# Two score banks, one projection bank and a new hand-written order in the attention part of a two-layer kernel

## The chip, the core and the metric

The kernel runs on one core of a Trainium2 chip. [...] The metric is the device time of one execution in microseconds. The profile is one such execution; its times are counted from its first instruction.

## What is computed

Two layers act on 2048 tokens of 128 features. The change touches the attention of the first one, causal linear attention with random features, 16 heads of 64:

```python
sq = 0.5 * jnp.sum(x * x, axis=-1, keepdims=True)
return jnp.exp(x @ W - sq) * INV_SQRT_NF            # _favor_plus, W: 64 x 128
...
S = S + jnp.einsum('bhd,bhe->bhde', k_t, v_t)       # per token t
z = z + k_t
num = jnp.einsum('bhd,bhde->bhe', q_t, S)
den = jnp.einsum('bhd,bhd->bh', q_t, z) + EPS
```

The layer goes on with x + (num / den) @ Wo, a norm, and a mixture of 32 small experts of which 4 are chosen per token. The second layer (an RWKV block of four sublayers and another mixture of experts) isn't touched.

## The kernel before

Tokens are worked through in four groups of 512 (`G`), two sequences each. Groups 2 and 3 are one hardware loop with group 1 ahead of it and group 4 behind it; `g` is the group. In a group eight passes `p` handle a pair of heads each. All matrices are f32, so the profile shows each matmul as two matrix instructions, one after the other.

The steps of a pass, with the names that the profile's lines stand for:

- `proj(g, p, s)` (PE L399, 128x512): queries (`s` = 0, weights `wq`) and keys (`s` = 1, `wk`) of both heads into banks 0 and 1 (`PROJ[s]`).
- `squares` (ACT L962 and L963: a copy, and the squares) and `copy_odd`, `square_odd` (DVE L1536, L1541) turn such a bank into `stack`, for the even and the odd head. The matmul that reads `stack` waits for the semaphores `stack_even` or `stack_odd`.
- `features(p, s, h)` (PE L415, 128x512), four in a pass, alternate between banks 2 and 3 (`FEAT`); `exps` (ACT L971) writes each through an exponential to `feat`.
- `score(p, i)` (PE L423 with 256 columns and L425 with 128), four in a pass, one for each head of each sequence, all into bank 4 (`SC`); `mask` (DVE L1547) multiplies the bank by the causal mask into `scores`. A score waits until the one before it is masked.
- `attend(p, b)` (PE L436, L437): scores times values for both heads of a sequence into banks 5 and 6 (`AV`), numerators and denominators alike. It waits for `masked`, and for `scaled` of the pass before, since it overwrites those banks.
- `log_sums`, `invert_sums` (ACT L980 twice, L986) invert the denominators; `excess` (DVE L1554), `scale` (L1560), `correct` (L1568) form the normalised result `yt`.
- `project_out(g, p)` (PE L407, 128x512) adds the pair's share of the output in bank 7 (`OUT`).

The pass `p` of PE is written out by hand: it projects pair `p`, scores pair `p-1` between the features of `p`, attends `p-1` twice in a row, and projects out pair `p-2`. Between the last features of a group and the first of the next (the seam) stand the last pair's scores, the eight value matmuls of the next group (`values`, PE L389, in banks 0 and 1, copied to `v_aug` by DVE L1521 and ACT L953), and the first projections. In the first three passes of groups 2 to 4 the router of the group before is worked in: centring and variance (L332, L336), logits (L351), the choice of experts on DVE, and the turned gates (L364). Behind the last group `up` and `down` (L521, L533) begin the experts; `hidden` (DVE L1651) stands between them. Engines take their instructions strictly in the order written, so one that waits holds all behind it.

Of the kernel before, what the change touches and what calls it, by code (L numbers as in the profile page):

```python
# [20 lines left out]
ALU = mybir.AluOpType  # L21
# [3 lines left out]
P = 128  # L25
# [73 lines left out]
def two_blocks(nc, ins, out):  # L99
    with ExitStack() as ctx:  # L100
# [226 lines left out]
        def _(pe):  # L327
# [49 lines left out]
            PROJ, FEAT, SC, AV, OUT = (0, 1), (2, 3), 4, (5, 6), 7  # L377

            def values(g, k, first=False):

                if k == 0:
                    pe.wait_ge(S["ng_ready"], g + 1)
                if k < 2:
                    pe.wait_ge(S["stack_odd"], 16 * g)
                    pe.wait_ge(S["stack_even"], 16 * g)
# [3 lines left out]
                pe.matmul(bank[PROJ[k % 2]][:, :], ng[:, t * P:(t + 1) * P], wv[:, half * G:(half + 1) * G],  # L389
                          start=True, stop=True).then_inc(S["v_done"], 1)  # L390

            def proj(g, p, s, first):
                if p == 0:
                    pe.wait_ge(*evicted(g, 2 * NT - 2 + s, first))
                else:
                    pe.wait_ge(S["stack_odd"], 16 * g + 2 * (p - 1) + s + 1)
                    pe.wait_ge(S["stack_even"], 16 * g + 2 * (p - 1) + s + 1)
                w = wq if s == 0 else wk
                pe.matmul(bank[PROJ[s]][:, :], w[:, p * P:(p + 1) * P], ng[:, :], start=True,  # L399
                          stop=True).then_inc(S["proj_done"], 1)  # L400
# [8 lines left out]

            def attend_group(g, first, final):  # L410
                def features(p, s, h):
                    f = 4 * p + 2 * s + h
                    pe.wait_ge(S["stack_odd" if h else "stack_even"], 16 * g + 2 * p + s + 1)
                    pe.wait_ge(S["feat_exp"], 32 * g + max(f - 1, 0))
                    pe.matmul(bank[FEAT[f % 2]][:, :], wfeat[:, h, :], stack[:, s, h, :], start=True,  # L415
                              stop=True).then_inc(S["feat_done"], 1)

                def score(p, i):
# [6 lines left out]
                    pe.matmul(bank[SC][:, T:T + P], fk[:, b * T + P:(b + 1) * T],  # L425
# [15 lines left out]
                side, ahead = not first, not final  # L441
                for p in range(NP):
                    c, d = p >= 1, p >= 2
                    if first or p > 0:
                        for s in range(2):
                            proj(g, p, s, first)
                    if c:
                        score(p - 1, 0)
                    features(p, 0, 0)
                    if side and p == 0:  # L450
                        project_out(j, NP - 1)
                    if side and p == 2:
                        turn_gates(j, E0, OUT)
                    if c:
                        score(p - 1, 1)
                    features(p, 0, 1)
                    if side and p == 0:
                        pe.wait_ge(S["x1_added"], j + 1)
                        center_group(norm_moe0(j), group(x, j), OUT)
                    if side and p == 1:  # L460
                        logits(j, E0, OUT)
                    if c:
                        score(p - 1, 2)
                    features(p, 1, 0)
                    if c:
                        score(p - 1, 3)
                        attend(p - 1, 0)
                        attend(p - 1, 1)
                    features(p, 1, 1)
                    if d:  # L470
                        project_out(g, p - 2)
                    if side and p == 0:
                        variance_group(norm_moe0(j), SIDE0[0], OUT)
                for i in range(4):
                    if ahead:
                        values(g + 1, i)
                    score(NP - 1, i)
                attend(NP - 1, 0)
                attend(NP - 1, 1)
                project_out(g, NP - 2)  # L480
                if ahead:
                    for k in range(NT, 2 * NT):
                        values(g + 1, k)
                    for s in range(2):
                        proj(g + 1, 0, s, False)

            pe.wait_ge(S["warm_ready"], 1)
            for _ in range(2):
                pe.matmul(bank[PROJ[0]][:, :], WARM[:, 0:P], WARM, start=True, stop=True)
# [26 lines left out]
            pe.wait_ge(S["keys_in"], 16)  # L516
            pe.wait_ge(S["vals_in"], 16)

            def up(g, c, b):
                pe.wait_ge(S["h_done"], 16 * g + max(c - 1, 0))  # L520
                pe.matmul(bank[b][:, :], keys[:, c * P:(c + 1) * P], group(nrm, g),  # L521
                          start=True, stop=True).then_inc(S["up_done"], 1)

            pe.wait_ge(S["feat_exp"], 32 * NG + 32)
            for c in range(2):
                up(1, c, 2 + c)
            project_out(NG, NP - 1)
# [8 lines left out]
            def experts0(g, first):  # L536
                for c in range(C0 + 2):
                    if c < C0 and not (first and c < 2):
                        up(g, c, 2 + c % 2)
                    if c >= 2:  # L540
                        down(g, c - 2, 6)
                    if first:
                        if c == 1:
                            pe.wait_ge(S["x1_added"], NG + 1)
                            center_group(norm_moe0(NG), group(x, NG), SIDE)
                        if c == 3:
                            variance_group(norm_moe0(NG), SIDE0[0], SIDE)
                        if c == 6:
                            logits(NG, E0, SIDE)
                        if c == 12:  # L550
# [330 lines left out]
        def _(act):  # L881
# [64 lines left out]
            PROJ, FEAT, AV, OUT = (0, 1), (2, 3), (5, 6), 7  # L946

            def values(g, k):
# [5 lines left out]
                               bank[PROJ[k % 2]][:, :].rearrange("p (h i e) -> p h i e", h=hv, i=2),  # L954
                               ACT.Identity).then_inc(S["v_evac2"], 1)

            def attend_group(g, side, final):
                def squares(p, s):
# [3 lines left out]
                    act.activation(stack[0:64, s, 0, :], bank[PROJ[s]][0:64, :], ACT.Identity)  # L962
                    act.activation(stack[64:128, s, 0, :], bank[PROJ[s]][0:64, :],  # L963
# [24 lines left out]
                j = g - 1  # L988
                for p in range(NP):
                    squares(p, 0)  # L990
                    squares(p, 1)
                    exps(p, 0)
                    exps(p, 1)
                    if side and p == 0:
                        square_group(norm_moe0(j), SIDE0, OUT)
                    exps(p, 2)
                    if side and p == 1:
                        gate_exp(j, E0)
                    if p >= 1:
                        log_sums(p - 1)  # L1000
                        invert_sums(p - 1)
                    exps(p, 3)
                    if side and p == 0:
                        rstd_group(norm_moe0(j), SIDE0, OUT)
                if not final:
                    values(g + 1, 1)
                    values(g + 1, 3)
# [6 lines left out]
            for k in range(NT, 2 * NT):  # L1014
                values(1, k)
# [384 lines left out]
        def _(dve):  # L1400
# [113 lines left out]
            PROJ, SC, AV, OUT = (0, 1), 4, (5, 6), 7  # L1514

            def values(g, k):
# [5 lines left out]
                                bank[PROJ[k % 2]][:, :].rearrange("p (h i e) -> p h i e", h=hv, i=2)  # L1522
                                ).then_inc(S["v_evac"], 1)
# [5 lines left out]

            def attend_group(g, first, final):  # L1530
                def copy_odd(p, s):
# [4 lines left out]
                    dve.tensor_copy(y, bank[PROJ[s]][64:128, :]).then_inc(S["odd_copied"], 1)  # L1536
# [589 lines left out]
```

## Time and profile before

| | us |
|---|---|
| median of 3 runs | 944.65 |
| lowest, highest | 944.46, 947.78 |
| the profiled execution | 944.19 |
| its span, first to last instruction | 942.4 |
| attention, first projection to the start of the experts' steady run | 20.84 to 455.23 |

A row of the chain of waits says when a piece of the chain began, how long it lasted, and on what. A row of the timeline gives start, length, engine, line, operation, what is written and read, count, and in brackets the engine's idle time before it with what ended it. Lengths of matmul rows in the timeline and in the groups reach to the end of the pipeline; in the chain adjacent matmuls follow without overlap, so there the lengths can be added.

### The profile page before, as it was taken

What the parts mean: (1) busy time and instruction counts of PE and PEld (TensorE: products, weight loads), DVE (VectorE), ACT (ScalarE), POOL (GpSimd) and SP (SyncE); (2) the same over time, 40 slices, a digit from 0 to 9 for tenths busy, and PEclk for the clock granted to TensorE, in tenths of its full rate; (3) what the DMA queues carried; (4) which work ended last, traced back from release to release, by engine and by line L of the source; (5) the groups of instructions that cost most, each with busy time, mean ns of one, the idle gap of its engine ahead of it and who ended that gap; (6) DMA issues with size and microseconds to landing.
All of it is one profiled execution on the core that took longest, in us unless ns stands there. A gap on an engine that the chain in (4) does not pass through costs nothing.

```text
span 942.4 us, 10472 instructions
## 1 busy us (share of the span) xinstructions
PE 912.6 (97%) x2798; PEld 465.4 (49%) x2798; DVE 670.0 (71%) x1153; ACT 521.5 (55%) x858; POOL 93.9 (10%) x86
## 2 busy tenths in 40 slices
PE   9999999999999999997999999999999999999998
PEld 3566646665566556664444444343443443334443
DVE  3566657667676667766544486899999999756665
ACT  5555455554655455552110143989898989884222
POOL 0000000000000000000000011123332323401000
PEclk9999999999999999999899999999999999999999
DMA  9200000000000002100354520000000000043333
GB/s 353 114 0 1 1 1 3 1 0 1 0 3 0 0 0 59 35 1 1 98 145 140 155 67 23 0 1 0 1 0 1 0 1 0 1 91 69 75 83 91
DMA packets 17502, 38.15 MB, mean 40 GB/s; under 512 B 2416, under 2 KB 2672, under 8 KB 16944
## 3 DMA queue, kind: packets, MB, share of 16 engines
q1 hardware_dynamic: 17456, 37.61, 14.3%
q8 instruction: 20, 0.33, 0.1%
q14 instruction: 26, 0.21, 0.1%
HBM read 36.16 MB, written 1.44 MB: 40 GB/s over the span
## 4 chain that ended last, share of the span: by engine, by line
PE 83%; ACT 7%; issue 4%; DVE 3%; POOL 0%; ACTq 0%; DVEq 0%; POOLq 0%
PE bank L415 11%; PE bank L423 7%; PE bank L436 6%; PE bank L533 6%; PE bank L521 5%; PE bank L668 5%; PE bank L399 4%; PE bank L616 4%; PE bank L794 3%; PE bank L776 3%; PE bank L657 3%; PE bank L425 3%; PE bank L437 3%; PE bank L782 3%; PE bank L407 3%
## 5 line engine op out<-in xcount | busy, mean ns | idle before, releaser
L415 PE MATMUL bank<-stack,wfeat 128*128 128x512 f32 x256 | 133.0, 604 | 3.6 <-ACT stack L963 3.2
L971 ACT ACTIVATE feat<-bank 128x512 f32<-128x512 f32 x128 | 75.9, 593 | 69.6 <-PE bank L415 67.9
L1547 DVE TENSOR_TENSOR scores<-bank,consts 128x384 f32<-128x384 f32 x128 | 71.4, 557 | 46.4 <-PE bank L425 45.7
L980 ACT ACTIVATE hr<-bank,vec 64x512 f32<-64x512 f32 x64 | 43.6, 682 | 97.8 <-PE bank L437 96.9
L423 PE MATMUL bank<-feat 128*128 128x256 f32 x256 | 83.6, 408 | 5.7 <-DVE scores L1547 2.2
L1554 DVE SCALAR_TENSOR_TENSOR hr<-bank,hr 64x512 f32<-64x512 f32 x64 | 44.1, 689 | 57.7 <-ACT hr L986 56.6
L423 PEld LDWEIGHTS bank<-feat 128*128 128x128 f32 x256 | 40.3, 188 | 84.7 <-issue 69.0
L436 PE MATMUL bank<-scores,v_aug 128*128 128x256 f32 x256 | 77.7, 385 | 0.0
L1651 DVE SCALAR_TENSOR_TENSOR hh<-bank,gb 128x512 f32<-128x512 f32 x64 | 44.0, 689 | 46.4 <-PE bank L521 45.4
L657 PE MATMUL bank<-wk,wrwkv 128*128 128x512 f32 x128 | 61.6, 602 | 5.3 <-ACT feat L1140 5.0
L521 PE MATMUL bank<-nrm,wmoe 128*128 128x512 f32 (+1 forms) x128 | 65.9, 601 | 0.0
L533 PE MATMUL bank<-hh,wmoe 128*128 128x512 f32 x128 | 64.7, 595 | 0.6 <-DVE hh L1651 0.6
L668 PE MATMUL bank<-feat,wrwkv 128*128 128x512 f32 x128 | 62.7, 593 | 0.0
L1536 DVE COPY stack<-bank 64x512 f32<-64x512 f32 x64 | 44.5, 695 | 19.0 <-PE bank L399 13.3
L1224 ACT ACTIVATE hr<-bank 128x512 f32<-128x512 f32 (+1 forms) x36 | 21.5, 596 | 61.0 <-PE bank L776 61.0
L425 PEld LDWEIGHTS bank<-feat 128*128 128x128 f32 x256 | 48.6, 190 | 6.6
L437 PEld LDWEIGHTS bank<-scores,v_aug 128*128 128x128 f32 x256 | 48.6, 190 | 6.6
L425 PE MATMUL bank<-feat 128*128 128x128 f32 x256 | 49.2, 274 | 0.0
L437 PE MATMUL bank<-scores,v_aug 128*128 128x128 f32 x256 | 49.2, 274 | 0.0
L415 PEld LDWEIGHTS bank<-stack,wfeat 128*128 128x128 f32 x256 | 39.3, 190 | 15.3 <-issue 8.4
L1541 DVE TENSOR_TENSOR stack<-stack 64x512 f32<-64x512 f32 x64 | 44.0, 688 | 2.1
L1560 DVE SCALAR_TENSOR_TENSOR yt<-bank,hr 64x512 f32<-64x512 f32 x64 | 43.8, 685 | 1.0
(191 smaller groups left out, 1678.5 us busy)
## 6 DMA issues: line engine op xcount, KB each, us to landing
gb<-gates SPq DMA_DIRECT2D x96, 256.0 KB, 4.1
wrwkv<-in_wrwkv_dram SPq DMA_DIRECT2D x1, 3328.0 KB, 19.2
wgu<-in_wgu_dram SPq DMA_DIRECT2D x1, 1088.0 KB, 20.8
x<-in_x_dram SPq DMA_DIRECT2D x4, 256.0 KB, 4.5
wmoe<-in_keys_dram SPq DMA_DIRECT2D x1, 1024.0 KB, 9.9
wmoe<-in_vals_dram SPq DMA_DIRECT2D x1, 1024.0 KB, 11.7
out_dram<-x SPq DMA_DIRECT2D x4, 256.0 KB, 6.3
wdn<-in_wdn_dram SPq DMA_DIRECT2D x1, 576.0 KB, 21.7
```

The lines of the kernel that those rows point to most:

```text
L415: pe.matmul(bank[FEAT[f % 2]][:, :], wfeat[:, h, :], stack[:, s, h, :], start=True, stop=True).then_inc(S["feat_done"], 1)
L423: pe.matmul(bank[SC][:, 0:T], fk[:, b * T:b * T + P], fq[:, b * T:(b + 1) * T], start=True, stop=True)
L425: pe.matmul(bank[SC][:, T:T + P], fk[:, b * T + P:(b + 1) * T], fq[:, b * T + P:(b + 1) * T], start=True, stop=True).then_inc(S["score_don ...
L436: pe.matmul(o, v0, sc[:, 0:T], start=True, stop=False)
L437: mm = pe.matmul(o[:, P:T], v1, sc[:, T:T + P], start=False, stop=True)
L521: pe.matmul(bank[b][:, :], keys[:, c * P:(c + 1) * P], group(nrm, g), start=True, stop=True).then_inc(S["up_done"], 1)
L533: pe.matmul(bank[b][:, :], vals[:, c, :], hh[:, c % 3, :], start=(c == 0), stop=(c == C0 - 1)).then_inc(S["down_done"], 1)
L657: pe.matmul(bank[6 + j % 2][:, :], wrwkv[:, n // NG, 4 + j, :], xck, start=True, stop=True).then_inc(S["ck_done"], 1)
L668: mm = pe.matmul(bank[RCV][:, :], wrwkv[:, n // NG, 9 + j, :], ckr[:, j, :], start=(j == 0), stop=(j == FC - 1))
L971: act.activation(feat[:, p % 2, i // 2, i % 2, :], bank[FEAT[i % 2]][:, :], ACT.Exp).then_inc(S["feat_exp"], 1)
L1536: dve.tensor_copy(y, bank[PROJ[s]][64:128, :]).then_inc(S["odd_copied"], 1)
L1547: dve.tensor_tensor(scores[:, i, :], bank[SC][:, 0:3 * P], causal, ALU.mult).then_inc(S["masked"], 1)
```

## The change

PSUM's banks are dealt out anew. Scores alternate between banks 1 and 4, so that a score waits only for the mask of the score two before it. All projections go through bank 0, one by one: a projection waits until ACT and DVE have taken the one before out of it. The next group's values go through the feature banks 2 and 3 (only the first group's still through 0 and 1). The orders of PE, ACT and DVE are rewritten to suit. A new placement puts two expert matmuls (`up`) between the last group's last scores, three `hidden` ahead of its last normalisation, and that group's last `project_out`, add, norm and router three or four expert chunks later than before. The functions' arithmetic is unchanged. The core of the diff:

```diff
-            PROJ, FEAT, SC, AV, OUT = (0, 1), (2, 3), 4, (5, 6), 7
+            PROJ, FEAT, SC, AV, OUT = 0, (2, 3), (1, 4), (5, 6), 7
+            FIRST_V = (0, 1)
...
-            def proj(g, p, s, first):
-                if p == 0:
-                    pe.wait_ge(*evicted(g, 2 * NT - 2 + s, first))
-                else:
-                    pe.wait_ge(S["stack_odd"], 16 * g + 2 * (p - 1) + s + 1)
-                    pe.wait_ge(S["stack_even"], 16 * g + 2 * (p - 1) + s + 1)
+            def proj(g, p, s, first=False):
+                if first and p == 0 and s == 0:
+                    pe.wait_ge(*evicted(g, 2 * NT - 2, True))
+                    pe.wait_ge(*evicted(g, 2 * NT - 1, True))
+                pe.wait_ge(S["odd_copied"], 16 * g + 2 * p + s)
+                pe.wait_ge(S["stack_even"], 16 * g + 2 * p + s)
...
-                    pe.wait_ge(S["masked"], 32 * g + 4 * p + i)
-                    pe.matmul(bank[SC][:, 0:T], fk[:, b * T:b * T + P], fq[:, b * T:(b + 1) * T],
+                    pe.wait_ge(S["masked"], 32 * g + 4 * p + i - 1)
+                    pe.matmul(bank[SC[i % 2]][:, 0:T], fk[:, b * T:b * T + P], fq[:, b * T:(b + 1) * T],
...
+                    score(p - 1, 0)
+                    score(p - 1, 1)
                     features(p, 0, 0)
...
+                    proj(g, p, 1)
+                    features(p, 0, 1)
+                    score(p - 1, 2)
+                    score(p - 1, 3)
...
                     features(p, 1, 0)
...
+                    attend(p - 1, 0)
                     features(p, 1, 1)
...
+                    if p < NP - 1:
+                        proj(g, p + 1, 0)
+                    if p >= 2:
                         project_out(g, p - 2)
...
+                    attend(p - 1, 1)
...
+                    up(1, 0, FEAT[0])
+                score(NP - 1, 2)
...
+                    up(1, 1, FEAT[1])
+                score(NP - 1, 3)
...
                     if first:
-                        if c == 1:
+                        if c == 4:
+                            project_out(NG, NP - 1)
+                        if c == 5:
                             pe.wait_ge(S["x1_added"], NG + 1)
...
                 for p in range(NP):
-                    squares(p, 0)
-                    squares(p, 1)
+                    if p >= 2:
+                        log_sums(p - 2)
+                        invert_sums(p - 2)
                     exps(p, 0)
+                    squares(g, p, 1)
                     exps(p, 1)
...
+                else:
+                    for c in range(3):
+                        hidden(1, c, FEAT[c % 2])
+                normalise(NP - 1)
+                correct(NP - 1)
```

**PE, a pass in the middle of a group, before.** L415 is a feature matmul, L423 with L425 a score, L436 with L437 half an attend, L407 the output projection, L399 the projections.

```order
L423 MATMUL bank<-feat 128x256
L425 MATMUL bank<-feat 128x128
L415 MATMUL bank<-stack,wfeat 128x512
L423 MATMUL bank<-feat 128x256
L425 MATMUL bank<-feat 128x128
L415 MATMUL bank<-stack,wfeat 128x512
L423 MATMUL bank<-feat 128x256
L425 MATMUL bank<-feat 128x128
L415 MATMUL bank<-stack,wfeat 128x512
L423 MATMUL bank<-feat 128x256
L425 MATMUL bank<-feat 128x128
L436 MATMUL bank<-scores,v_aug 128x256
```

**PE, the same pass, now**, its first twelve rows. L430 with L432 is a score, L422 a feature matmul, L443 with L444 half an attend.

```order
L430 MATMUL bank<-feat 128x256
L432 MATMUL bank<-feat 128x128
L430 MATMUL bank<-feat 128x256
L432 MATMUL bank<-feat 128x128
L422 MATMUL bank<-stack,wfeat 128x512
L399 MATMUL bank<-ng,wk 128x512
L422 MATMUL bank<-stack,wfeat 128x512
L430 MATMUL bank<-feat 128x256
L432 MATMUL bank<-feat 128x128
L430 MATMUL bank<-feat 128x256
L432 MATMUL bank<-feat 128x128
L422 MATMUL bank<-stack,wfeat 128x512
```

Scores stood one by one between features; now they stand in pairs, with two features and the key projection between the pairs. The rest of the pass is half an attend step, the last feature, the next pair's query projection, the output projection, and the other attend step.

**DVE, the same pass, before.** L1554 is `excess`, L1536 and L1541 copy and square the odd head, L1547 masks, L1560 is `scale`, L1568 `correct`.

```order
L1554 SCALAR_TENSOR_TENSOR hr<-bank,hr 64x512
L1536 COPY stack<-bank 64x512
L1554 SCALAR_TENSOR_TENSOR hr<-bank,hr 64x512
L1547 TENSOR_TENSOR scores<-bank,consts 128x384
L1541 TENSOR_TENSOR stack<-stack 64x512
L1547 TENSOR_TENSOR scores<-bank,consts 128x384
L1560 SCALAR_TENSOR_TENSOR yt<-bank,hr 64x512
L1547 TENSOR_TENSOR scores<-bank,consts 128x384
L1560 SCALAR_TENSOR_TENSOR yt<-bank,hr 64x512
L1547 TENSOR_TENSOR scores<-bank,consts 128x384
```

**DVE, the same pass, now.** L1585 masks, L1592 is `excess`, L1598 `scale`, L1574 and L1579 copy and square, L1606 is `correct`.

```order
L1585 TENSOR_TENSOR scores<-bank,consts 128x384 x2
L1592 SCALAR_TENSOR_TENSOR hr<-bank,hr 64x512 x2
L1598 SCALAR_TENSOR_TENSOR yt<-bank,hr 64x512 x2
L1574 COPY stack<-bank 64x512
L1579 TENSOR_TENSOR stack<-stack 64x512
L1606 SCALAR_TENSOR_TENSOR yt<-hr,yt 128x512
L1585 TENSOR_TENSOR scores<-bank,consts 128x384 x2
L1574 COPY stack<-bank 64x512
L1579 TENSOR_TENSOR stack<-stack 64x512
```

The whole normalisation stands in one piece between the two pairs of masks.

**PE, the end of the last group, before.** L407 is first pair 6's, then pair 7's output projection; L521 and L533 are the experts' `up` and `down`, L332 the centring.

```order
L437 MATMUL bank<-scores,v_aug 128x128
L407 MATMUL bank<-yt,wo 128x512
L521 MATMUL bank<-nrm,wmoe 128x512 x2
L407 MATMUL bank<-yt,wo 128x512
L332 MATMUL bank<-x,consts 128x512
L521 MATMUL bank<-nrm,wmoe 128x512
L533 MATMUL bank<-hh,wmoe 128x512
```

**PE, the same place, now.** L412 is `up`, L552 `down`.

```order
L444 MATMUL bank<-scores,v_aug 128x128
L407 MATMUL bank<-yt,wo 128x512
L412 MATMUL bank<-nrm,wmoe 128x512
L552 MATMUL bank<-hh,wmoe 128x512
L412 MATMUL bank<-nrm,wmoe 128x512
L552 MATMUL bank<-hh,wmoe 128x512
L412 MATMUL bank<-nrm,wmoe 128x512
L552 MATMUL bank<-hh,wmoe 128x512
L407 MATMUL bank<-yt,wo 128x512
L412 MATMUL bank<-nrm,wmoe 128x512
L552 MATMUL bank<-hh,wmoe 128x512
L332 MATMUL bank<-x,consts 128x512
```

Six expert matmuls now stand between the last two output projections, and two more ahead of the centring.

## Rows read from the trace of the kernel before

**Rows 1.** The page, part 1: busy us, share of span, instructions.
```profile
PE 912.6 (97%) x2798; PEld 465.4 (49%) x2798; DVE 670.0 (71%) x1153; ACT 521.5 (55%) x858; POOL 93.9 (10%) x86
```

**Rows 2.** Chain of waits, 280 to 310 us: start, length, piece.
```profile
291.53 0.43 PE bank L423 x2
291.96 0.22 PE bank L425 x2
292.18 0.98 PE bank L415 x2
293.22 0.67 PE bank L423 x2
...
294.11 0.86 PE bank L415 x2
294.98 0.55 PE bank L423 x2
...
297.38 0.44 PE bank L436 x2
...
301.73 1.72 PE bank L399 x4
303.44 0.43 PE bank L423 x2
```

**Rows 3.** Groups by line of DVE and ACT, 44 to 120 us, columns as in the page.
```profile
L1547 DVE TENSOR_TENSOR scores<-bank,consts 128x384 f32<-128x384 f32 x26 | 14.5, 557 | 8.1 <-PE bank L425 8.0
L1554 DVE SCALAR_TENSOR_TENSOR hr<-bank,hr 64x512 f32<-64x512 f32 x12 | 8.3, 690 | 13.0 <-ACT hr L986 12.8
...
L971 ACT ACTIVATE feat<-bank 128x512 f32<-128x512 f32 x23 | 13.6, 592 | 13.6 <-PE bank L415 13.5
L980 ACT ACTIVATE hr<-bank,vec 64x512 f32<-64x512 f32 x13 | 8.9, 683 | 20.2 <-PE bank L437 20.0
L986 ACT ACTIVATE hr<-hr,vec 128x512 f32<-128x512 f32 x6 | 4.3, 722 | 0.2
```

**Rows 4.** Timeline of PE where groups 2, 3 and 4 begin: first features.
```profile
126.63 1.12 PE L415 MATMUL bank<-stack,wfeat 128*128 128x512 f32 x2 [0.59 <-ACT stack L963]
...
234.29 1.12 PE L415 MATMUL bank<-stack,wfeat 128*128 128x512 f32 x2 [0.58 <-ACT stack L963]
...
341.80 1.12 PE L415 MATMUL bank<-stack,wfeat 128*128 128x512 f32 x2 [0.42 <-ACT stack L963]
```

**Rows 5.** Chain of waits, 120 to 162 us: the router's pieces.
```profile
138.65 0.81 PE bank L351 x8
...
149.52 0.44 PE bank L364 x4
```

**Rows 6.** Timeline where the first group begins.
```profile
20.84 1.08 PE L399 MATMUL bank<-ng,wq 128*128 128x512 f32 x2
21.11 0.60 ACT L953 ACTIVATE v_aug<-bank 128x512 f32<-128x512 f32 x1 [0.42 <-PE bank L389]
...
21.77 1.11 PE L399 MATMUL bank<-ng,wk 128*128 128x512 f32 x2
21.97 0.59 ACT L962 ACTIVATE stack<-bank 64x512 f32<-64x512 f32 x1 [0.26 <-PE bank L399]
...
22.57 0.59 ACT L963 ACTIVATE stack<-bank 64x512 f32<-64x512 f32 x1
```

**Rows 7.** Timeline of PE at the end of the last group.
```profile
433.45 0.70 PE L423 MATMUL bank<-feat 128*128 128x256 f32 x2 [1.00 <-ACT feat L971]
...
447.74 2.08 PE L407 MATMUL bank<-yt,wo 128*128 128x512 f32 x2 [3.21 <-DVE yt L1568]
...
450.60 2.08 PE L332 MATMUL bank<-x,consts 128*128 128x512 f32 x2 [0.78 <-DVE x L1528]
...
455.23 1.02 PE L521 MATMUL bank<-nrm,wmoe 128*128 128x512 f32 x2
```

**Rows 8.** Windows: us, busy by engine (PE, PEld, DVE, ACT, POOL), granted clock, DMA.
```profile
447.74:454.56 6.82, 6.03 (x7) 2.35 (x8) 2.02 (x4) 1.08 (x2) 0.00 (x0) 0.50 0.15 47
```

More of the change, by code:

```diff
@@ L408, in project_out, with up @@
                           stop=(p == NP - 1)).then_inc(S["wo_done"], 1)
+            def up(g, c, b):
+                pe.wait_ge(S["h_done"], 16 * g + max(c - 1, 0))
+                pe.matmul(bank[b][:, :], keys[:, c * P:(c + 1) * P], group(nrm, g),
+                          start=True, stop=True).then_inc(S["up_done"], 1)
             def attend_group(g, first, final):
@@ L414, in features @@
                     pe.wait_ge(S["feat_exp"], 32 * g + max(f - 1, 0))
+                    if f < 2 and not first:
+                        pe.wait_ge(*evicted(g, 2 * NT - 2 + f, False))
                     pe.matmul(bank[FEAT[f % 2]][:, :], wfeat[:, h, :], stack[:, s, h, :], start=True,
@@ L474, in attend_group @@
[L474 to L477, printed above, removed]
+                    attend(p - 1, 1)
+                if ahead:
+                    values(g + 1, 0)
+                score(NP - 1, 0)
+                score(NP - 1, 1)
+                if ahead:
+                    proj(g + 1, 0, 0)
+                    values(g + 1, 1)
+                else:
+                    pe.wait_ge(S["keys_in"], 16)
+                    pe.wait_ge(S["feat_exp"], 32 * NG + 32)
+                    up(1, 0, FEAT[0])
@@ L478, in attend_group @@
+                score(NP - 1, 2)
+                if ahead:
+                    values(g + 1, 2)
+                else:
+                    up(1, 1, FEAT[1])
+                score(NP - 1, 3)
+                if ahead:
+                    values(g + 1, 3)
                 attend(NP - 1, 0)
                 attend(NP - 1, 1)
+                if ahead:
+                    values(g + 1, 4)
+                    values(g + 1, 5)
                 project_out(g, NP - 2)
                 if ahead:
-                    for k in range(NT, 2 * NT):
-                        values(g + 1, k)
@@ L484, in attend_group @@
-                    for s in range(2):
-                        proj(g + 1, 0, s, False)
+                    values(g + 1, 6)
+                    values(g + 1, 7)
             pe.wait_ge(S["warm_ready"], 1)
             for _ in range(2):
-                pe.matmul(bank[PROJ[0]][:, :], WARM[:, 0:P], WARM, start=True, stop=True)
+                pe.matmul(bank[PROJ][:, :], WARM[:, 0:P], WARM, start=True, stop=True)
             pe.wait_ge(S["const_in"], 16)
@@ L513, in _ @@
             attend_group(NG, False, True)
-            pe.wait_ge(S["keys_in"], 16)
             pe.wait_ge(S["vals_in"], 16)
[L519 to L527, printed above, removed]
+            pe.wait_ge(S["masked"], 32 * NG + 32)
             def down(g, c, b):
@@ L1014, in _ @@
             for k in range(NT, 2 * NT):
-                values(1, k)
+                values(1, k, first=True)
             attend_group(1, False, False)
@@ L1676, in experts0 @@
                             norm_group(norm_twice(g - 1), SIDE0, twice)
-                add_experts(g, 6)
+                add_experts(g, SC[1] if first else AV[1])
             def last_hidden(c):
```

223 lines of the change are left out of this document (114 added, 109 removed).

## The prediction

> **What bounds the kernel now.** I read the page's busy times first: TensorE is at 97% of the span, no other engine above 71% [rows 1]. That figure hides the waits, since the modelled length of a matmul overlaps the next one. So I went to the chain of waits of one pass in the middle of a group, where lengths can be added. It runs through PE alone, from 291.53 to 303.44 us, 11.91 us a pass [rows 2]. Where nothing holds PE back, a 512-column step (two matrix instructions) takes 0.86, a score 0.43 + 0.22 = 0.65, half an attend step 0.65 as well, two projections 1.72 [rows 2]. A pass has four features, four scores, four half attends, two projections and one output projection: 7 x 0.86 + 8 x 0.65 = 11.22. The missing 0.69 is seen in the same rows: 0.98 instead of 0.86 for the feature behind the first score, 0.67 and twice 0.55 instead of 0.43 for the second to fourth score [rows 2], and little things. Each of those scores waited for the mask of the one before, and a step that has just waited also gets its second weight load late, about 0.1. So PE is the bound, and what can be won is its waits and nothing else: about 6% of the attention, less at seams.
>
> Whole groups say the same. Group 2 takes 234.29 - 126.63 = 107.66 us, group 3 341.80 - 234.29 = 107.51 [rows 4]. Their work is 32 features, 16 projections, 8 values, 8 output projections, centring and variance, 66 x 0.86 = 56.8; 64 pairs of 0.65, 41.6; router 0.81 + 0.44 [rows 5]; together 99.6. Each loses 8.0 us.
>
> **A pass in the new order.** I laid it out, from its first score at 0. PE, if nothing waits: scores to 1.30, feature to 2.16, key projection to 3.02, feature to 3.88, scores to 5.18, feature to 6.04, attend to 7.34, feature to 8.20, query projection to 9.06, output projection to 9.92, attend to 11.22. A reader of PSUM starts 0.20 after PE goes on (ACT at 21.97, PE's next step at 21.77 [rows 6]).
> ACT: the logarithms wait for the last attend, so 0.20 + 2 x 0.68 + 0.72 = 2.3; exponential 2.36 to 2.95; the key squares 3.22 to 4.40 (two of 0.59 [rows 6]; other lengths [rows 3]). The third feature wants them at 5.18: slack 0.7.
> DVE: masks to 2.06 at 0.56 each; the four steps of the normalisation, 0.69 each [rows 3] (copy, square and correction are of that size too), 2.3 to 5.2. The attend at 6.04 wants them: slack 0.7 with hand-overs. Copy and square of the odd head to 6.6, wanted at 7.34: slack 0.7. Correction to 7.3, wanted at 9.06; masks to 8.5, wanted at 9.92. Query copy and square 9.3 to 10.7, wanted from 12.5 on.
> The second score waits for a mask of the last pass, the third for one that ended at 1.4: both waits are gone, and so is the late load behind them. The two projections are over 5 us apart, so one bank suffices there: the squares of the key projection end at 4.40, the next projection comes at 8.20. All slacks are positive: the pass should take 11.2. Were a step of this cycle 0.7 later than laid out, waits would return.
>
> **Groups 2 and 3.** Of 8.0 us a group I leave 0.5. In the seam the last pair's normalisation (a1 ends 9.5 after the seam begins, + 0.20 + 2.1 for ACT + 5 x 0.69, behind DVE's last value copy) is ready 0.25 after PE has reached the group's last output projection, a late load adds 0.1, and the third feature of the new group meets the squares of its keys about 0.1 late. The rest is covered: value copies by attend steps, squares by the three features and the centring. In passes 1 and 2 DVE also carries the choice of experts; I followed it, and the odd copies and gates still come 0.3 to 0.8 before PE wants them. 2 x 7.5 = 15.0 won. Bounds: 5 a group if each of those thin slacks fails once with its late load, 8 if none of my 0.5 appears.
>
> **Group 1.** From its first projection at 20.84 to 126.63 it takes 105.8 [rows 4, 6]; work 65 x 0.86 + 64 x 0.65 = 97.5, so 8.3 are lost. The new order loses at its start, where one projection bank has no cover. The first projection must wait for the last value copy, which ends at 21.71 [rows 6]: 0.9 later than now. The second must wait for both ACT copies of the first, 0.20 + 1.18 + 0.1 = 1.5 [rows 6]. Then ACT does an exponential ahead of the key squares: 0.20 + 0.59 + 1.18 + 0.1 = 2.1 behind the first feature, of which the second covers 0.86: 1.2. The first feature of pass 1 waits 0.2, and late loads make 0.4. Together 4.2 stay, 4.1 are won. Bounds 2 and 6.
>
> **Group 4 and the end.** From 341.80 to the last pair's first score at 433.45 are 91.65 us [rows 4, 7]; work 55 x 0.86 + 56 x 0.65 + 1.25 = 84.95; lost 6.7, kept 0.5: 6.2 won. From 433.45 to 455.23 are 21.8 [rows 7]; work is four scores, four half attends, and 7 steps of 0.86: 11.2. So 10.6 are lost: each score waits in full for a mask, PE stands 3.2 for the last correction and 0.8 for the add [rows 7], and from 447.74 on the granted clock is 0.50 (1.2 in place of 2.4 GHz) for 6.82 us [rows 8], half of which is about 3.4. Now two expert matmuls lie between the scores, six before the last output projection. What stays: log and inverse for pair 6 end at 2.3, DVE does its four steps with a mask between them to 5.7, and the attend behind reaches PE at 4.5: 1.4 wait. The second attend wants the last mask, 0.5; the third score 0.15, the last output projection 0.1. 2.2 stay, 8.4 are won. Bounds: 5 if the clock falls all the same, 10 without any wait.
> PE did nothing for over 3 us before that fall; with 1.00 us idle before 433.45 the clock stood [rows 7]. The longest wait that I leave is 1.5, nearer to the second. The Trainium skill's page "TensorE: Matmul & The Clock Gate" ("A second HAM failure mode: psum-queue depth-cycling") speaks against the change here: short idle times between groups of matmuls, as a kernel cycles through PSUM's banks, are said to make the clock swing. By that rule the 8.4 would be 5.0, and the start of group 1 with its three short waits would pay as much again; the trace does not bear it out, since the clock stood behind the 1.00 us at 433.45.
> The late router of group 4 costs PE nothing: same steps, and the experts of its group come three groups later. Its gates are stored later by three chunks; SP's queue then holds the third spread of group 2 about 5 us, and by the experts' pace of two steps of 0.86 a chunk it still lands before its `hidden`. Behind 455.23 the work is what it was.
>
> **The sum.** 4.1 + 15.0 + 6.2 + 8.4 = 33.7. The profiled execution took 944.19, so 910.5; the median lies 0.46 above it: 911.
>
> **Rivals.**
> (a) As laid out, 911. All wanted times are from measured lengths, and the same orders of latency hold throughout the trace.
> (b) The covers are too thin. Engines hand over more slowly than I wrote, the slacks of 0.7 in attend and features fail, and half of the 0.69 stays in each of 28 passes: 28 x 0.34 = 9.6 worse, 920. For it: three slacks of the same size in one cycle. Against it: 0.7 is several times the 0.1 to 0.2 that a hand-over takes.
> (c) The clock falls once or twice, at the start of group 1 or at the end. Each fall costs 3.4 [rows 8]: 914 to 918. For it: three waits of 0.9 to 1.5 within 6 us. Against it: [rows 7] at 433.45.
> (d) The new order does not do what it says: the masks' engine, not the mask's place, is what scores wait for, and DVE falls behind wherever the normalisation stands in one piece. Then the passes stay at 11.9 and only the end is won at most: 936 to 944. Against it: DVE's work in a pass is 4 x 0.56 + 9 x 0.69 = 8.4 of 11.2.
> (e) Slower. The single projection bank makes a ring: projection, two ACT copies, exponential, next projection. Where the logarithms that now stand at the head of ACT's pass hold the key squares, the third feature waits every pass, and the next projection behind it. It decides once the squares end more than 0.7 late; to be slower than 944 each of 28 passes would have to lose 33.7 / 28 = 1.2 more, so the squares 1.9 late. Two waits as at the start of group 1 (1.5 and 1.2) in each pass would do it: 28 x 2.7 - 33.7 = +42, 986. The layout speaks against it.
>
> **How the numbers follow.** Chances: (a) 0.74, (b) 0.11, (c) 0.08, (d) 0.04, (e) 0.03. The time is that of (a). Its own bounds are 33.7 with 2 x 0.5 + 1.6 + 1.9 better, 906, and 2 x 2.5 + 2.1 + 3.4 worse, 921; (b) and (c) lie inside. I give 905 to 922. A measurement of this kernel tells about 0.5% from no change, 4.7 us: faster 0.94, same 0.03, slower 0.03.
>
> **What would show it.** In the chain of waits a pass takes 11.2 us and every score 0.43 + 0.22; DVE's masks are no releaser of PE. Groups 2 and 3 take about 100 us each. The first group begins with three waits of 0.9 to 1.5. The granted clock stays at 1.00 through the end of attention, and the last output projection waits hardly. The forecast is wrong if features wait for `stack` or attends for `yt` and `hr` in every pass (b), if a stretch at 0.50 is seen (c), or if projections wait for ACT's copies beyond the start (e).

## The result and the profile after

The changed kernel takes 911.49 us in the median of four runs (911.40 to 913.78), against 944.56 (943.78 to 947.78) of the kernel before: a ratio of 0.9649, with a 95% interval of 0.9623 to 0.9676. The forecast was 911, with a range of 905 to 922. The profiled execution took 911.40, its span is 909.6, against 942.4 before: 32.8 us less. In one of the four executions (913.78) the granted clock averaged 0.996 over the span, against 1.00 in the profiled one, so in that one it fell somewhere.

In the rows PE is TensorE, PEld its weight loads, DVE is VectorE, ACT is ScalarE and POOL is GpSimd. GpSimd reads no PSUM bank in this kernel: its rows name only buffers in SBUF.

The page's busy times and the granted clock, of the kernel after, answer to [rows 1] and [rows 8]:

```profile
PE 888.3 (98%) x2798; PEld 470.0 (52%) x2798; DVE 667.7 (73%) x1153; ACT 525.9 (58%) x858; POOL 94.1 (10%) x86
...
PEclk9999999999999999999999999999999999999999
```

The instructions on PE are the same 2798, and its share rose by one point only. As before, that share tells little. The digit 8 that the clock's row had in its twentieth slice is gone. The windows view of the end of attention (columns as in [rows 8]) shows the clock at full rate:

```profile
400.00:430.00 30.00, 28.59 (x100) 16.60 (x99) 20.37 (x32) 9.54 (x15) 0.00 (x0) 1.00 0.18 50
```

**A pass in the middle of a group**, in the chain of waits from 280 to 310 us of the kernel after (start, length, piece), to be laid beside [rows 2]:

```profile
287.06 0.43 PE bank L430 x2
287.49 0.22 PE bank L432 x2
287.71 0.43 PE bank L430 x2
...
288.37 0.86 PE bank L422 x2
289.23 0.86 PE bank L399 x2
290.08 0.86 PE bank L422 x2
290.94 0.43 PE bank L430 x2
...
293.11 0.43 PE bank L443 x2
...
296.14 0.86 PE bank L407 x2
...
298.30 0.43 PE bank L430 x2
```

Every score is 0.43 + 0.22, every 512-column step 0.86; the pieces 0.98, 0.67 and 0.55 of [rows 2] don't occur. From one pass's first score to the next are 298.30 - 287.06 = 11.24 us, where 11.91 were before.

**Who held PE**, in the waits view of PE from 20 to 425 us (engine and line, releaser: total us, times, longest). This is the whole list:

```profile
PE bank L399 <- ACT stack L985: 1.4, 1, 1.4
PE bank L443 <- DVE yt L1598: 1.2, 1, 1.2
PE bank L399 <- ACT v_aug L975: 1.1, 1, 1.1
PE bank L422 <- ACT stack L985: 0.9, 1, 0.9
PE bank L407 <- DVE yt L1606: 0.5, 1, 0.5
```

VectorE's mask (L1585) releases PE nowhere. Three of the five stand at the start of the first group, one at the end of the last.

**The groups.** The timeline of PE where groups 2, 3 and 4 begin, to be laid beside [rows 4]:

```profile
122.28 1.02 PE L422 MATMUL bank<-stack,wfeat 128*128 128x512 f32 x2
123.78 1.12 PE L407 MATMUL bank<-yt,wo 128*128 128x512 f32 x2 [0.48 <-DVE yt L1606]
...
222.93 1.02 PE L422 MATMUL bank<-stack,wfeat 128*128 128x512 f32 x2
224.00 1.13 PE L407 MATMUL bank<-yt,wo 128*128 128x512 f32 x2
...
323.21 1.02 PE L422 MATMUL bank<-stack,wfeat 128*128 128x512 f32 x2
324.28 1.13 PE L407 MATMUL bank<-yt,wo 128*128 128x512 f32 x2
```

From a group's first feature to its L407 are 1.07 us in groups 3 and 4 (0.86 of work, 0.21 of wait) and 1.50 in group 2 (0.64 of wait, 0.48 of it in the profile's count). Two more rows of the timeline, of ScalarE, show that group 2's feature did begin at 122.28: its exponential starts 0.20 after 122.28 + 0.86, just as in group 3.

```profile
123.34 0.60 ACT L993 ACTIVATE feat<-bank 128x512 f32<-128x512 f32 x1 [1.06 <-PE bank L422]
...
223.99 0.60 ACT L993 ACTIVATE feat<-bank 128x512 f32<-128x512 f32 x1 [1.12 <-PE bank L422]
```

What came late is `yt`. VectorE's last value copy of that seam begins 0.63 after PE has gone on from the matmul that it copies (at 118.85); in the next seam it is 0.20 (219.50). From the copy to `yt` VectorE's steps follow each other without a gap in both.

```profile
119.48 0.69 DVE L1550 COPY v_aug<-bank 128x512 f32<-128x512 f32 x1 [0.53 <-PE bank L389]
...
219.70 0.69 DVE L1550 COPY v_aug<-bank 128x512 f32<-128x512 f32 x1 [0.17 <-PE bank L389]
```

The traces of all the runs below that have the new order show this wait of 0.47 or 0.48 before the same L407. Why the copy starts 0.43 late there stays open. Group 2 lasts 100.65 us (107.66 before), group 3 100.28 (107.51).

**The first group's start**, timeline of PE, beside [rows 6]:

```profile
14.36 6.07 PE L389 MATMUL bank<-wv,ng 128*128 128x512 f32 x12
21.47 1.10 PE L399 MATMUL bank<-ng,wq 128*128 128x512 f32 x2 [1.05 <-ACT v_aug L975]
23.95 1.10 PE L399 MATMUL bank<-ng,wk 128*128 128x512 f32 x2 [1.37 <-ACT stack L985]
...
27.66 1.98 PE L422 MATMUL bank<-stack,wfeat 128*128 128x512 f32 x4 [0.90 <-ACT stack L985]
...
31.79 1.12 PE L422 MATMUL bank<-stack,wfeat 128*128 128x512 f32 x2
```

The same value matmuls began at 14.94 before:

```profile
14.94 5.64 PE L389 MATMUL bank<-wv,ng 128*128 128x512 f32 x11
```

So this execution was 0.58 us ahead before it came to anything that the change touches; where a start of group 1 is compared below, I take 20.84 - 0.58 = 20.26 for the time at which the old order would have begun it. This head start is scatter: over the ten traces of this study these value matmuls begin between 14.21 and 15.01.

**The end of the last group**, timeline of PE, beside [rows 7]:

```profile
408.74 0.60 PE L430 MATMUL bank<-feat 128*128 128x256 f32 x2
...
414.65 0.67 PE L443 MATMUL bank<-scores,v_aug 128*128 128x256 f32 x2 [1.23 <-DVE yt L1598]
...
423.97 1.12 PE L407 MATMUL bank<-yt,wo 128*128 128x512 f32 x2
...
427.51 1.02 PE L412 MATMUL bank<-nrm,wmoe 128*128 128x512 f32 x2
```

At 427.51 PE has done ten expert steps, `up` and `down` together; before, at 455.23, it had done four, and all else was the same. Six steps of 0.86 earlier, at 422.35, both kernels stand at the same amount of work: 13.6 us behind the last pair's first score, 21.8 before.

### The profile page after: what moved, and what is told of

It is laid out like the page before. It is cut to its first block, busy times and chain, and to the rows that moved or that the text cites. A ratio compares the mean times of both kernels' runs of the same rounds, so it can differ in the third digit from the quotient of the medians.

```text
span 909.6 us, 10466 instructions
## 1 busy us (share of the span) xinstructions
PE 888.3 (98%) x2798; PEld 470.0 (52%) x2798; DVE 667.7 (73%) x1153; ACT 525.9 (58%) x858; POOL 94.1 (10%) x86
## 4 chain that ended last, share of the span: by engine, by line
PE 87%; ACT 5%; issue 3%; DVE 3%; POOL 0%; DVEq 0%; ACTq 0%; POOLq 0%
PE bank L422 12%; PE bank L443 6%; PE bank L430 6%; PE bank L399 6%; PE bank L552 6%; PE bank L412 6%; PE bank L689 5%; PE bank L637 4%; PE bank L815 3%; PE bank L797 3%; PE bank L444 3%; PE bank L432 3%; PE bank L678 3%; PE bank L407 3%; PE bank L803 3%
## 5 line engine op out<-in xcount | busy, mean ns | idle before, releaser
L422 PE MATMUL bank<-stack,wfeat 128*128 128x512 f32 x256 | 130.6, 595 | 0.9 <-ACT stack L985 0.9
L1585 DVE TENSOR_TENSOR scores<-bank,consts 128x384 f32<-128x384 f32 x128 | 68.3, 554 | 34.8 <-PE bank L432 30.7
L1574 DVE COPY stack<-bank 64x512 f32<-64x512 f32 x64 | 44.3, 692 | 46.3 <-PE bank L399 40.7
L443 PE MATMUL bank<-scores,v_aug 128*128 128x256 f32 x256 | 76.5, 380 | 1.4 <-DVE yt L1598 1.2
L430 PE MATMUL bank<-feat 128*128 128x256 f32 x256 | 76.5, 381 | 0.0
L552 PE MATMUL bank<-hh,wmoe 128*128 128x512 f32 x128 | 64.7, 594 | 0.6 <-DVE hh L1564 0.6
L412 PE MATMUL bank<-nrm,wmoe 128*128 128x512 f32 (+1 forms) x128 | 65.2, 593 | 0.0
L443 PEld LDWEIGHTS bank<-scores,v_aug 128*128 128x128 f32 x256 | 43.4, 191 | 29.9 <-issue 28.1
L422 PEld LDWEIGHTS bank<-stack,wfeat 128*128 128x128 f32 x256 | 41.9, 191 | 22.7 <-issue 19.5
L430 PEld LDWEIGHTS bank<-feat 128*128 128x128 f32 x256 | 42.0, 191 | 21.0 <-issue 20.3
L432 PEld LDWEIGHTS bank<-feat 128*128 128x128 f32 x256 | 48.6, 190 | 6.6
L444 PEld LDWEIGHTS bank<-scores,v_aug 128*128 128x128 f32 x256 | 48.6, 190 | 6.6
L1592 DVE SCALAR_TENSOR_TENSOR hr<-bank,hr 64x512 f32<-64x512 f32 x64 | 44.0, 688 | 9.5 <-ACT hr L1008 8.7
L432 PE MATMUL bank<-feat 128*128 128x128 f32 x256 | 49.2, 274 | 0.0
L444 PE MATMUL bank<-scores,v_aug 128*128 128x128 f32 x256 | 49.2, 274 | 0.0
L984 ACT ACTIVATE stack<-bank 64x512 f32<-64x512 f32 x64 | 37.8, 590 | 14.9 <-PE bank L399 14.5
## 6 DMA issues: line engine op xcount, KB each, us to landing
wmoe<-in_vals_dram SPq DMA_DIRECT2D x1, 1024.0 KB, 11.8
wdn<-in_wdn_dram SPq DMA_DIRECT2D x1, 576.0 KB, 21.8
```

Of the source, the lines that this page charges most:

```text
L430: pe.matmul(bank[SC[i % 2]][:, 0:T], fk[:, b * T:b * T + P], fq[:, b * T:(b + 1) * T], start=True, stop=True)
L432: pe.matmul(bank[SC[i % 2]][:, T:T + P], fk[:, b * T + P:(b + 1) * T], fq[:, b * T + P:(b + 1) * T], start=True, stop=True).then_inc(S["sc ...
L443: pe.matmul(o, v0, sc[:, 0:T], start=True, stop=False)
L444: mm = pe.matmul(o[:, P:T], v1, sc[:, T:T + P], start=False, stop=True)
L552: pe.matmul(bank[b][:, :], vals[:, c, :], hh[:, c % 3, :], start=(c == 0), stop=(c == C0 - 1)).then_inc(S["down_done"], 1)
L1585: dve.tensor_tensor(scores[:, i, :], bank[SC[i % 2]][:, 0:3 * P], causal, ALU.mult).then_inc(S["masked"], 1)
```

## The experiments

The theory: PE's own work is the bound. What was won is PE's waits: for masks, which the second score bank takes away; at seams and at the end, which the order fills; and the half clock, which followed one long stand. ScalarE and VectorE are covered with some 0.7 us to spare (only ScalarE's cover is tested below). The rivals: the order does it and not the bank; the end's gain isn't the stand's; the projection bank makes a tight ring with ScalarE.

### One score bank in the new order

```diff
-            PROJ, FEAT, SC, AV, OUT = 0, (2, 3), (1, 4), (5, 6), 7
+            PROJ, FEAT, SC, AV, OUT = 0, (2, 3), (4, 4), (5, 6), 7
...
-                    pe.wait_ge(S["masked"], 32 * g + 4 * p + i - 1)
+                    pe.wait_ge(S["masked"], 32 * g + 4 * p + i)
...
-                    if side and p == 2:
-                        copy_gates(j, E0, OUT)
                     mask(p - 1, 2)
+                    if side and p == 2:
+                        copy_gates(j, E0, OUT)
```

> The new order with all scores in bank 4: each score waits for the mask just before it. Two things differ from the changed kernel: that wait, and the copy of the gates, which stands behind the third mask of pass 2 (ahead of it the engines would wait for each other). Theory (the second score bank is what lets PE run through): in a pass the second score waits for the first mask, 0.9 us with its late load; the fourth waits for the third mask, which VectorE reaches only behind the whole normalisation, copy, square and correction, at 8.5 us of the pass instead of 5.5, 3.1 us. A pass takes 15.3 instead of 11.25, the kernel about 1025 us. Rival (it is the order, pairs spread over the pass, that frees PE, and one bank would do): a pass stays under 11.9, the kernel under 930.

Measured: 1070.2 us, ratio 1.1325 (1.1276 to 1.1375). A pass takes 17.1 us (its first feature starts at 255.26, the next pass's at 272.39). The timeline of PE in one of them, and the windows view of two stretches of it:

```profile
261.63 0.67 PE L430 MATMUL bank<-feat 128*128 128x256 f32 x2 [2.98 <-DVE scores L1585]
262.14 0.47 PE L432 MATMUL bank<-feat 128*128 128x128 f32 x2
262.40 1.92 PE L422 MATMUL bank<-stack,wfeat 128*128 128x512 f32 x2
```

```profile
262.40:265.60 3.20, 3.20 (x9) 1.99 (x8) 0.56 (x1) 0.60 (x1) 0.00 (x0) 0.50 0.00 0
265.80:279.30 13.50, 9.78 (x39) 6.25 (x38) 7.79 (x12) 6.23 (x10) 0.61 (x1) 1.00 0.00 1
```

The two waits came as expected: 0.91 before the second score and 3.15 before the fourth, measured from the end of PE's work before them, each with a late load of 0.08, 4.2 together. What the expectation lacked is the clock. In this pass it is at 0.50 for 3.4 us behind the stand of 3.15 us (2.98 in the profile's count) and costs 1.7 more: 11.2 + 4.2 + 1.7 = 17.1.

Over the whole attention the granted clock falls 23 times, for 82 us in all, which cost about 40 of the 159 us that the span grew by; the waits are the rest. The length of the one stand ahead does not decide it: of the 23 stands of 2.98 the first had no fall behind it, and one fall came behind a wait of 2.07, where a wait of 2.06 in the group before had none (rows of the timeline, then windows):

```profile
52.27 0.67 PE L430 MATMUL bank<-feat 128*128 128x256 f32 x2 [2.98 <-DVE scores L1585]
...
326.56 0.67 PE L430 MATMUL bank<-feat 128*128 128x256 f32 x2 [2.07 <-DVE scores L1585]
```

```profile
52.27:58.27 6.00, 6.00 (x23) 3.88 (x24) 1.71 (x3) 2.37 (x4) 0.00 (x0) 1.00 0.00 1
327.40:330.60 3.20, 3.20 (x5) 1.35 (x5) 2.89 (x5) 0.60 (x1) 0.00 (x0) 0.50 0.00 0
```

So the new order lives by the second bank; with one it is far worse than the old one, which was spaced for one bank. VectorE's normalisation in one piece, harmless in the changed kernel, is then what the fourth score waits for.

### Scores one by one, as before, with two banks

```diff
                     score(p - 1, 0)
-                    score(p - 1, 1)
                     features(p, 0, 0)
+                    score(p - 1, 1)
                     proj(g, p, 1)
                     features(p, 0, 1)
                     score(p - 1, 2)
-                    score(p - 1, 3)
...
                     features(p, 1, 0)
+                    score(p - 1, 3)
                     attend(p - 1, 0)
```

> Two score banks as in the changed kernel, but PE takes the scores one by one between the features, as before: score 0, feature, score 1, key projection, feature, score 2, feature, score 3, attend. Theory (a score waits for the mask two before it, so the spacing matters little; what is left is thin cover on VectorE, whose normalisation starts 0.6 us later, and on ScalarE, whose key squares end 4.4 us into the pass when the third feature is due at 4.5): a pass takes 11.3 to 11.4, the kernel 912 to 916. Rival (the pairs are needed): late loads and waits come back at each single score, a pass of 11.7 to 11.9, the kernel 924 to 930.

Measured: 913.93 us (913.51 to 914.28), ratio 0.9671 (0.9638 to 0.9703). In the chain of waits from 280 to 303 us one feature of a pass is longer, and every score is whole:

```profile
...
293.35 0.43 PE bank L430 x2
294.00 0.97 PE bank L422 x2
294.96 0.43 PE bank L430 x2
```

The 0.11 is the third feature's late load: the key squares just about reach it. A pass takes 11.35 in groups 2 and 3, 11.28 in the others. With two banks and the rest of the new order, the old spacing of the scores gives nearly the whole gain; pairing the scores is worth 0.1 a pass, 2.4 us in all, by the cover that it gives ScalarE and not by the scores.

### The kernel before with the new end alone

```diff
                     score(NP - 1, i)
+                    if final and i < 2:
+                        up(1, i, FEAT[i])
...
+                else:
+                    for c in range(3):
+                        hidden(1, c, 2 + c % 2)
                 for h in range(2):
                     excess(NP - 1, h)
...
-            for c in range(2):
-                up(1, c, 2 + c)
-            project_out(NG, NP - 1)
...
+                        if c == 4:
+                            project_out(NG, NP - 1)
+                        if c == 5:
                             pe.wait_ge(S["x1_added"], NG + 1)
```

(with the router and the add of the last group where the changed kernel has them)

> The kernel before with the new end alone: two expert up-matmuls between the last group's last scores, three hidden steps ahead of its last normalisation, its last output projection at the fifth expert chunk, add, norm and router later. Theory (the end is worth 8 to 9 us by itself: 1.7 of score waits, the 3.2 us stand and what follows it, and 3.4 of the half clock that came behind it): 935 to 937 us, and the granted clock stays at 1.00 through the end. Rival (the clock falls for another reason than the 3.2 us stand): 939 to 940, with a stretch at 0.50 behind the end of attention.

Measured: 934.69 us (934.60 to 934.84), ratio 0.9891 (0.9858 to 0.9925); 9.5 us less than the 944.19 of before beside it. The two traces differ by 9.5 as well; 0.58 of it is head start, so the end gave 8.9, as expected. The last output projection no longer stands behind an idle PE, and the clock holds (timeline of PE, then windows):

```profile
447.37 1.12 PE L407 MATMUL bank<-yt,wo 128*128 128x512 f32 x2
```

```profile
430.00:460.00 30.00, 28.22 (x85) 14.34 (x85) 17.24 (x28) 7.06 (x11) 2.04 (x5) 1.00 0.27 70
```

So the end stands by itself: it needs neither the second score bank nor the new passes. It also bears on the clock: the old kernel's mean granted clock was 0.991 to 0.996 in all seven executions run beside this one, and 1.00 in all four of this kernel, from which the stand of 3.21 us, two score waits and the 0.78 for the add are gone. Which of those waits mattered was not separated. In e1 most stands of 2.98 went with a fall, but not all, and one wait of 2.07 did; behind waits up to 1.5 no trace here shows one in the attention.

### Two projection banks at the first group's start

```diff
-                if first and p == 0 and s == 0:
-                    pe.wait_ge(*evicted(g, 2 * NT - 2, True))
-                    pe.wait_ge(*evicted(g, 2 * NT - 1, True))
-                pe.wait_ge(S["odd_copied"], 16 * g + 2 * p + s)
-                pe.wait_ge(S["stack_even"], 16 * g + 2 * p + s)
+                if first and p == 0:
+                    pe.wait_ge(*evicted(g, 2 * NT - 2 + s, True))
+                else:
+                    pe.wait_ge(S["odd_copied"], 16 * g + 2 * p + s)
+                    pe.wait_ge(S["stack_even"], 16 * g + 2 * p + s)
...
                 if not side:
                     squares(g, 0, 0)
+                    squares(g, 0, 1, 1)
```

(PE, ACT and DVE take bank 1 for that one projection)

> The changed kernel, with the first group's first key projection in bank 1, which no score uses yet, and ScalarE taking it ahead of the first exponential. Theory (the three waits at the start, 1.1, 1.5 and 1.1 us, come from the single projection bank and that exponential alone): the first feature of pass 1 of group 1 starts at 29.2 to 29.6 us instead of 31.8, and all after it shifts: 909.0 us. Rival (those waits hide another one, of features for exponentials or for VectorE's squares): less than 1 us is won, 910.5 or more.

Measured: 908.42 us (908.01 to 910.77), ratio 0.9621 (0.9585 to 0.9656), where 909.0 was expected; run again beside the next one 908.63 (907.91 to 908.78). The timeline of PE:

```profile
20.33 1.08 PE L399 MATMUL bank<-ng,wq 128*128 128x512 f32 x2
...
22.69 3.88 PE L422 MATMUL bank<-stack,wfeat 128*128 128x512 f32 x8 [0.33 <-ACT stack L985]
...
28.71 1.13 PE L422 MATMUL bank<-stack,wfeat 128*128 128x512 f32 x2
```

The feature that stood at 31.79 stands at 28.71, 3.1 us earlier, and the span is 3.1 shorter (906.5 against 909.6). From the first projection to it are 8.38 us, as in the kernel before (8.46, 20.84 to 29.30). The feature came 0.5 to 0.9 before the time that I had named: 0.5 of it is the head start, which this execution has too and which I had not taken off. The forecast's account of the start holds, and the loss there was avoidable.

### A third expert matmul at the end

To the kernel of e4, in the last group, on PE and, in the last four lines, on VectorE (the output projection, add, norm and logits follow one chunk later):

```diff
                 if ahead:
                     values(g + 1, 3)
+                else:
+                    pe.wait_ge(S["stack_even"], 16 * NG + 16)
+                    pe.wait_ge(S["odd_copied"], 16 * NG + 16)
+                    pe.matmul(bank[PROJ][:, :], keys[:, 2 * P:3 * P], group(nrm, 1),
+                              start=True, stop=True).then_inc(S["up_done"], 1)
                 attend(NP - 1, 0)
...
-                    for c in range(3):
-                        hidden(1, c, FEAT[c % 2])
+                    for c in range(4):
+                        hidden(1, c, PROJ if c == 2 else FEAT[c % 2])
```

> The start of e4, and at the end of the last group a third up-matmul into the idle projection bank, right ahead of the attend step that waits 1.4 us; a fourth hidden step ahead of the last normalisation, and the last output projection, add, norm and logits one chunk later. Theory (0.86 of that 1.4 us can be filled, since the wait is for VectorE's scaling and not for PE's own work): 1.0 us less than e4, 907.4. Rival (the chain on VectorE from the last attend to the last correction sets the end, and the fourth hidden step lengthens it by 0.8): no gain, the wait moves to the last output projection.

> The kernel of e4 once more, on the same chip as e5, for the comparison of the two: 908.4 as there by either theory.

Measured on one chip: 908.06 us (907.41 to 908.18) with it, ratio 0.9618 (0.9604 to 0.9631), and 908.63 without. The two timelines of PE at the attend step, with the third matmul (L508) and, below, without:

```profile
410.77 1.02 PE L508 MATMUL bank<-nrm,wmoe 128*128 128x512 f32 x2
412.17 0.67 PE L443 MATMUL bank<-scores,v_aug 128*128 128x256 f32 x2 [0.37 <-DVE yt L1605]
```

```profile
412.02 0.67 PE L443 MATMUL bank<-scores,v_aug 128*128 128x256 f32 x2 [1.23 <-DVE yt L1600]
```

The wait shrank by the 0.86 that was put into it, and the last output projection did not wait longer, as the rival had it. The spans differ by 0.7, although the trace with it began its value matmuls 0.14 later (15.01 against 14.87): 0.84 gained, as much as was filled. The medians differ by 0.57, with ranges that overlap: the traces show the gain, the times are on its side but don't prove it. This is the fastest kernel of the study.

### ScalarE loaded by one and by three copies a pass

```diff
                     exps(p, 0)
+                    if p >= 2:
+                        for _ in range(3):
+                            act.activation(rs[:, _ * G:_ * G + G], consts[:, 0:G], ACT.Identity)
                     squares(g, p, 1)
```

(`range(1)` in the first of them)

> The changed kernel with one more ScalarE instruction of 0.59 us (a copy that nobody reads) in each pass from the third on, 24 in all, ahead of the key squares. Theory (PE is the bound and the key squares have 0.7 us of slack): no change, 911.4 to 912. Rival (ScalarE sits in a tight ring with the single projection bank, so that added length is paid): 24 x 0.59 = 14 us more, 925.

> The same with three such copies, 1.78 us a pass. Theory: the key squares end at 6.0 in the pass, the third feature was due at 5.2, so PE waits 0.85 and 0.1 for a late weight load in 24 passes: 23 us more, about 934. Rival (ring): 24 x 1.78 = 43 us more, 954.

Measured: 911.76 us (911.32 to 913.47) with one, ratio 0.9663 (0.9646 to 0.9680), the same as the changed kernel; 924.3 (924.22 to 924.39) with three, ratio 0.9791 (0.9773 to 0.9810), 12.8 more. The waits view of PE from 20 to 425 us, with three:

```profile
PE bank L422 <- ACT stack L985: 7.9, 22, 0.9
```

So there is cover, and it ends: no ring, for which the cost would have started at the first copy. The size of the second was off: 12.8 where 23 were expected. The copies come 0.52 apart and not 0.59, and the first starts 0.1 before the exponential ahead of it ends, so three push the squares back by 1.2 where I had laid out 1.5. PE waits 0.54 (groups 2 and 3) or 0.47 (groups 1 and 4) and 0.10 for the late load in a pass, instead of 0.95, and such passes take 11.8 to 11.9. They are 21 of the 24 (the 22nd wait in the row is that at the first group's start): in pass 2 of groups 2, 3 and 4 the turning of the gates, 0.44, stands ahead of the third feature, and no wait shows. The slack before the third feature is then the 0.66 that the layout had, and the 0.26 that ScalarE idles ahead of the squares comes on top.

## Why the prediction was right

- **The pass.** Laid out: 11.2. Measured: 11.24, with no score waiting. The covers were given as 0.7; e6 and e7 put the key squares' at 0.66. VectorE's covers held, but how much was left of them no run shows.
- **Groups 2 and 3.** 7.5 each were forecast, 7.0 (107.66 - 100.65) and 7.2 (107.51 - 100.28) came. The output projection at the seam waits 0.21 at the start of groups 3 and 4, and the step behind it is 0.1 late, where 0.25 and 0.1 were written. At the start of group 2 it waits 0.64: that 0.4 more, VectorE's late value copy, the layout did not have. The rest of the shortfall is rounding: 0.86 and 0.65 for steps that take a few ns more.
- **Group 1.** 4.1 forecast; 105.8 - (122.28 - 20.26) = 3.8 came. The waits at its start were 1.05, 1.37 and 0.90 idle in the profile's count, near the 0.9, 1.5 and 1.2 laid out. From 20.26 to the feature at 31.79 are 11.53 us, of which seven steps of 0.86 and two scores of 0.65, 7.3, are work: the 4.2 that were to stay did stay. e4 gave about 3 us of them back. The missing 0.3 is small change: a pass of 11.24 for 11.22, and values and seam as in the other groups, where I had left nothing for them.
- **Group 4 and the end.** 6.2 forecast, 91.65 - (408.74 - 323.21) = 6.1 came; 8.4 forecast, 21.8 - 13.6 = 8.2 came. The attend step waited 1.23 in the profile's count (1.4 laid out). e3 shows the end alone to be worth 8.9 in the old kernel, where it also fills two of the old score waits.
- **The sum.** 3.8 + 7.0 + 7.2 + 6.1 + 8.2 = 32.3, and 0.6 of head start, make the 32.8 of the spans but for rounding; 33.7 had been written. That the median came within 0.5 of 911 owes something to that 0.6.
- **The rivals.** (b), thin covers: they were thin and held; e2 shows what it costs when one just gives, 0.1 a pass. (d) and (e) were refuted by the pass and by e6.
- **The clock, rival (c).** In the profiled execution it held through three short waits within some six microseconds, so the rule of the Trainium skill's page "TensorE: Matmul & The Clock Gate" on short idle times between groups of matmuls ("A second HAM failure mode: psum-queue depth-cycling"), which the page gives for a bf16 kernel, was not borne out there; the longest wait of the changed attention was 1.37 us. My argument, that the length of the longest wait decides, was weaker than I made it: e1 has a stand of 2.98 without a fall and a wait of 2.07 with one. And in the execution of 913.78 us the clock did fall; where, no profile shows.
- **Not tried.** The second score bank in the old kernel's orders: e1 takes the bank from the new order and e2 the pairing, but what the rest of the new order adds to the bank is not isolated. VectorE loaded as e6 and e7 load ScalarE. The seams of groups 2 and 3 by themselves: how a group's 7 us divide between its passes and its seam is read from the traces and was not isolated by a run.

## What to carry to other kernels

Where TensorE is the bound, lay one period out by hand from measured lengths and look for the smallest slack of each hand-over. A second bank for the results that another engine must read before the next write paid far more here than their spacing did (e1 and e2); the bank may come from a step that has several microseconds of other work between its uses, but at a start, where nothing lies between, that step wants its second bank back. At an end, put the next stage's independent matmuls into the waits, and keep TensorE from standing for 2 to 3 us: where the half clock came behind a stand of 3 it cost from half as much (e1) to as much again (the kernel before). Before two traces are compared to a few tenths of a microsecond, take off by how much one was ahead at a point that the change doesn't touch.

## What was not expected of the hardware

The clock fell periodically: with a stand of 3.15 us in most passes of e1 the granted clock went to 0.50 for 3.4 us and back to 1.00, 22 times, and once for 6.8 us. In a pass of 17.1 us a wait of 3.15 so cost 4.9. And ScalarE's copies from SBUF to SBUF took 0.62 us each by the profile but started 0.52 apart, so that the next instruction came 1.56 us after the first of three.
